# Two of four batches through expert-sorted tiles in a mixture-of-experts kernel

**Profile.** The page is one execution under the profiler, slowest core; times in us unless marked ns, Lnnn a source line. Parts: engine busy times, 40 slices in busy tenths (PEclk is TensorE's granted clock), DMA queues, the critical chain, the costliest instruction groups (busy, mean ns, idle before and its releaser), DMA issues.

```text
span 195.7 us, 2986 instructions
## 1 busy us (share of the span) xinstructions
PE 169.4 (87%) x1082; PEld 144.3 (74%) x1082; DVE 120.3 (61%) x386; ACT 81.6 (42%) x131; POOL 38.7 (20%) x46
## 2 busy tenths in 40 slices
PE   1259749375999999999899999998999999999992
PEld 1128517163998888898797978997988998989992
DVE  2869967689246866868484566958335638142433
ACT  3051750118337252329555443278461333343420
POOL 0623600663007122420050022620000200000000
PEclk9999997955699999999999999999999999999999
DMA  5990000000000000000100000001000000100001
GB/s 185 299 374 4 0 0 0 2 3 0 0 0 0 3 2 0 0 5 10 44 3 0 0 0 3 0 0 55 3 0 0 3 0 0 55 3 0 0 0 54
DMA packets 2557, 5.44 MB, mean 28 GB/s; under 512 B 240, under 2 KB 1264, under 8 KB 2288
## 3 DMA queue, kind: packets, MB, share of 16 engines
q1 hardware_dynamic: 2112, 4.87, 6.5%
q10 hardware_dynamic: 432, 0.40, 1.2%
HBM read 4.22 MB, written 1.05 MB: 27 GB/s over the span
## 4 chain that ended last, share of the span: by engine, by line
PE 71%; DVE 13%; ACT 6%; issue 4%; POOL 3%; DMA 2%; DVEq 0%; ACTq 0%; POOLq 0%
PE y L582 29%; PE hid L544 9%; PE hid L548 8%; PE hid L545 8%; PE sc_a L647 2%; DVE xn L388 2%; ACT prob L330 2%; DVE score L447 2%; POOL rstd L261 2%; DMA xin<-in_x 2%; PE turn_b L600 2%; DVE rowmax L451 1%; ACT L311 1%; PE turn_b L632 1%; DVE rowsum L455 1%
## 5 line engine op out<-in xcount | busy, mean ns | idle before, releaser
L582 PEld LDWEIGHTS y<-wdn,silu 128*128 128x128 f32 x576 | 69.9, 193 | 3.1 <-issue 0.8
L582 PE MATMUL y<-wdn,silu 128*128 128x128 f32 x576 | 70.9, 277 | 0.0
L311 ACT ACTIVATE silu<-hid 128x512 f32<-128x512 f32 x72 | 42.3, 599 | 48.8 <-PE hid L548 46.1
L517 DVE SCALAR_TENSOR_TENSOR x<-y,comb,x 128x128 f32<-128x128 f32 x128 | 35.9, 343 | 34.7 <-PE y L582 34.5
L544 PE MATMUL hid<-x2t_hi,wup_hi 128*128 128x512 f32 x72 | 32.9, 456 | 3.9 <-ACT silu L311 3.9
L548 PE MATMUL hid<-x2t_lo,wup_hi 128*128 128x512 f32 x72 | 29.3, 407 | 0.0
L545 PE MATMUL hid<-x2t_hi,wup_lo 128*128 128x512 f32 x72 | 29.1, 405 | 0.0
L272 POOL TENSOR_TENSOR score<-score,rowmax 128x512 f32<-128x512 f32 (+1 forms) x15 | 17.3, 1152 | 37.4 <-DVE rowmax L451 37.4
L544 PEld LDWEIGHTS hid<-x2t_hi,wup_hi 128*128 128x128 f32 x72 | 14.1, 196 | 8.2 <-ACT silu L311 5.0
L260 POOL TENSOR_SCALAR vareps<-mv 128x4 f32<-128x4 f32 x8 | 1.8, 230 | 76.7 <-DVE mv L383 76.7
L548 PEld LDWEIGHTS hid<-x2t_lo,wup_hi 128*128 128x128 f32 x72 | 14.1, 195 | 3.3
(11 more groups left out here) (107 smaller groups left out, 203.0 us busy)
## 6 DMA issues: line engine op xcount, KB each, us to landing
wup<-in_w_up_t SPq DMA_DIRECT2D x1, 1152.0 KB, 8.4
wdn<-in_w_down_t SPq DMA_DIRECT2D x1, 1152.0 KB, 11.1
xin<-in_x SPq DMA_DIRECT2D x4, 256.0 KB, 8.5
out<-x SPq DMA_DIRECT2D x4, 256.0 KB, 2.0
msk<-in_mask SPq DMA_DIRECT2D x1, 256.0 KB, 8.8
cst<-in_query_in SPq DMA_DIRECT2D x1, 142.5 KB, 3.4
value_s<-in_value_in ACTq DMA_DIRECT2D x1, 132.0 KB, 3.6
rows_s<-in_rows_in ACTq DMA_DIRECT2D x1, 132.0 KB, 6.2
```

The lines of the kernel that those rows point to most:

```text
L311: nc.scalar.activation(silu[:, n % RING], hid[n % FC][:, :], ACT.Silu).then_inc(silu_ready, 1)
L517: last = nc.vector.scalar_tensor_tensor(x2[:, b, j], y[k % 2][:, j * D:(j + 1) * D], comb[:, b % 2, j, e - 1:e], x2[:, b, j], ALU.mult, AL ...
L582: last = nc.tensor.matmul(y[k % 2][:, j * D:(j + 1) * D], silu[:, (FC * k + c) % RING, j * P:(j + 1) * P], weight(wdn, c0 + c), start=(c = ...
```

**Timings so far.**

| what | value |
|---|---|
| time, median of 3 runs | 197.72 us (197.5 to 199.49) |
| the profiled execution: time, span | 197.82 us, 195.7 us |
| TensorE matmul busy | 169.4 us (87% of the span), 1082 instructions |
| VectorE busy | 120.3 us (61%) |
| ScalarE busy | 81.6 us (42%) |
| GpSimd busy | 38.7 us (20%) |
| mean granted TensorE clock | 0.956 |
| DMA packets | 5.44 MB |
| chain that ended last, by engine | TensorE 71%, VectorE 13%, ScalarE 6%, issue 4% |

**Task.**

```python
x = x + xattn(layernorm(x), ctx, ctx, mask, Wq, bq, Wk, bk, Wv, bv, Wo, bo)
xt = layernorm(x).reshape(-1, D)
probs = softmax(xt @ router_w.T + router_b)
top_vals, top_idx = top_k(probs, 2)
top_vals = top_vals / sum(top_vals)
combine = sum(one_hot(top_idx, E) * top_vals[..., None], axis=1)
h = einsum('td,efd->tef', xt, w_up)
y = einsum('tef,edf->ted', silu(h), w_down)
out = einsum('ted,te->td', y, combine)
out = out + shared_down(silu(shared_up(xt)))
x = x + out
```

**Patch.** Batches 2 and 3, and the shared expert of all batches, stay dense: 20 pairs in place of 36. For batches 0 and 1 the 2048 choices of row and expert are sorted by expert. TensorE counts the choices with a triangular matrix, VectorE turns the counts into the place of each choice and the expert of each of 23 tiles of 128 places, and GpSimd scatters the rows (128 features, target index, weight) into DRAM with 16 indirect DMAs. The tiles are read back, four to a step (a quad); SyncE copies each tile's expert weights within SBUF, at an offset from a register, into a ring of three quads. A step transposes the rows of one quad, makes the up products of the quad before and the down products of the one before that, all in float32; VectorE weighs the outputs and GpSimd scatters them to DRAM with one indirect DMA a tile. At the end they are read back and added to the rows. The attention's slots are laid out anew; shared pairs of batches 0 and 1 stand in slots 14 and 20, seven pairs of batch 2 in slots 28 to 40, the steps of the tiles in slots 42 to 49, and the other eleven pairs behind them. The up and down weights now lie side by side in one tile, and the sum of input and output bias is written over the input.

```diff
+SPARSE = 2
+NBJ = SPARSE * NT
+NTOK = NBJ * P
+TILES = (TOPK * NTOK + E * (P - 1)) // P
+QUAD = 4
+QUADS = -(-TILES // QUAD)
+WRING = 3
+ROW = D + 2
+R_IDX, R_W = D, D + 1
+S_TRI, S_ORDER, S_THR, S_TILE, S_IDX = 0, ROW, ROW + E * E, ROW + E * E + E, ROW + E * E + E + TILES
+
+SLOT_OF = [
+    dict(stats=0, rstd=0, apply=0, xt=0, xcopy=1, q=3, qhi=2, qlo=2, score=[3, 3, 4, 4], evac=[3, 4, 5, 6],
+         shift=[3, 4, 5, 6], exp=[3, 4, 5, 6], rowsum=[5, 6, 7, 7], rsum=7, rspread=7, rturn=8, rcopy=9,
+         pt=[6, 6, 7, 8], ptcopy=[4, 5, 6, 7], pv=8, ot=8, xb=7, wo=9, x2=9, rstd2=9, apply2=9, x2t=10, x2hi=11,
+         x2lo=10, logit=11, top=11, tanh=11, weigh=11, twin=12),
+    dict(stats=1, rstd=1, apply=2, xt=3, xcopy=4, q=7, qhi=6, qlo=7, score=[8, 8, 8, 9], evac=[8, 8, 9, 10],
+         shift=[8, 8, 9, 10], exp=[10, 11, 11, 11], rowsum=[12, 12, 12, 12], rsum=12, rspread=12, rturn=13, rcopy=13,
+         pt=[12, 13, 14, 14], ptcopy=[12, 13, 14, 14], pv=15, ot=15, xb=11, wo=16, x2=16, rstd2=16, apply2=17,
+         x2t=17, x2hi=17, x2lo=17, logit=18, top=18, tanh=18, weigh=18, twin=18),
+    dict(stats=10, rstd=10, apply=15, xt=18, xcopy=18, q=19, qhi=19, qlo=19, score=[20, 20, 21, 21],
+         evac=[20, 20, 21, 21], shift=[20, 20, 21, 21], exp=[20, 21, 21, 22], rowsum=[21, 21, 22, 22], rsum=22,
+         rspread=22, rturn=23, rcopy=23, pt=[22, 22, 23, 23], ptcopy=[22, 22, 23, 23], pv=24, ot=24, xb=19, wo=25,
+         x2=25, rstd2=25, apply2=26, x2t=26, x2hi=26, x2lo=26, logit=27, top=27, tanh=27, weigh=27),
+    dict(stats=17, rstd=17, apply=24, xt=27, xcopy=27, q=28, qhi=28, qlo=28, score=[29, 29, 30, 30],
+         evac=[29, 29, 30, 31], shift=[29, 29, 30, 31], exp=[31, 31, 31, 31], rowsum=[32, 32, 32, 32], rsum=33,
+         rspread=33, rturn=34, rcopy=34, pt=[32, 33, 33, 34], ptcopy=[32, 33, 33, 34], pv=35, ot=35, xb=33, wo=36,
+         x2=36, rstd2=36, apply2=37, x2t=38, x2hi=38, x2lo=38, logit=39, top=40, tanh=40, weigh=40),
+]
 
 
 UP_HI, UP_LO = [2, 2, 9], [2, 10, 14]
...
-VALUES_PRODUCT, VALUES, ROUTER = 5, 6, 7
+VALUES_PRODUCT, VALUES, ROUTER, SORTING = 5, 6, 7, 13
 BLOCK_KEYS = [0, 13, 19]
-
-SLOTS = UP0 + 2 * (NK - 1) + DOWN_LAG + 2
-BEGINS = [0, 0] + [UP0 + SLOTS_OF_BATCH * b - 28 for b in range(2, B)]
+RANK = 20
+SCATTER = [21, 23, 24, 26]
+STEP0 = 42
+STEPS = QUADS + 2
+COMBINE = [66, 72]
+
+PAIRS = [(b, 0) for b in range(SPARSE)] + [(b, e) for b in range(SPARSE, B) for e in range(NE)]
+NK = len(PAIRS)
+UP_AT = [14, 20] + [28 + 2 * i for i in range(7)] + [STEP0 + STEPS + 2 * i for i in range(NK - 9)]
+DOWN_AT = [slot + 3 for slot in UP_AT]
+ADD_AT = [slot + 4 for slot in UP_AT]
+SLOTS = ADD_AT[-1] + 1
+PAIR_OF_BATCH = [[q for q, (b, e) in enumerate(PAIRS) if b == batch] for batch in range(B)]
+
+
+def y_use(q):
+
+    return q if q == 0 else q + 1
+
+
+RANK_USE = 1
...
+def quad_tiles(s):
+
+    return range(QUAD * s, min(QUAD * (s + 1), TILES))
...
-        wup, wup_hi, wup_lo = (sb(n, [D, WCUT, NU * P // WCUT], t) for n, t in (("wup", F32), ("wup_hi", F32R), ("wup_lo", F32R)))
-        wdn = sb("wdn", [P, WCUT, NU * D // WCUT])
+        wall = sb("wall", [P, NE, 2 * F])
+        wup_hi, wup_lo = (sb(n, [D, NE, F], F32R) for n in ("wup_hi", "wup_lo"))
...
+        xs = nc.dram_tensor("xs", [TILES * P, ROW], F32).ap()
+        ys = nc.dram_tensor("ys", [TOPK * NTOK + TILES * P, D], F32).ap()
...
-            sp.dma_start(wup[:, :, :], w_up_t).then_inc(in_up, 16)
+            sp.dma_start(wall[:, :, 0:F], w_up_t.rearrange("d c (e f) -> d (c e) f", f=F)).then_inc(in_up, 16)
             sp.dma_start(msk[:, :, :, :], mask.rearrange("b a (p j) k -> p (b a) j k", j=NT)).then_inc(in_mask, 16)
-            sp.dma_start(wdn[:, :, :], w_down_t).then_inc(in_down, 16)
+            sp.dma_start(wall[:, :, F:2 * F], w_down_t.rearrange("p c (e f) -> p (c e) f", f=F)).then_inc(in_down, 16)
             for b in range(2, B):
                 sp.dma_start(xin[:, b], x[b].rearrange("(p j) d -> p j d", j=NT)).then_inc(in_x[b], 16)
-            for b in range(B):
-                sp.wait_ge(summed, NE * (b + 1))
+            sp.dma_start(srt[:, :, :], pick_const[TILES * P:, :].rearrange("(a p) c -> p a c", p=P)).then_inc(in_sort, 16)
+            sp.dma_start(xs.rearrange("(p r) c -> p (r c)", p=P),
+                         pick_const[0:TILES * P, :].rearrange("(p r) c -> p (r c)", p=P)).then_inc(rows_cleared, 16)
+
+            sp.wait_ge(tile_ready, 1)
+            sp.wait_ge(in_up, 16)
+            sp.wait_ge(in_down, 16)
+            _, start_of = nc.values_load_multi_w_load_instructions(tile_w[0:1, 0:TILES], engines=[mybir.EngineType.SP],
+                                                                   min_val=0, max_val=(E - 1) * 2 * F)
+            experts = wall[:, 1:NE].rearrange("p e f -> p (e f)")
+
+            def tile_weights(s):
+                if s >= WRING:
+                    sp.wait_ge(gdown_done, s - WRING + 1)
+                for i, t in enumerate(quad_tiles(s)):
+                    sp.dma_start(wt[:, s % WRING, i], experts[:, bass.ds(start_of[t], 2 * F)]).then_inc(in_wt[s], 16)
+
+            for s in range(WRING):
+                tile_weights(s)
+            sp.wait_ge(rows_sent, 16 * SPARSE * TOPK * NT)
+            for s in range(QUADS):
+                tiles = quad_tiles(s)
+                sp.dma_start(xg[:, tiles[0]:tiles[-1] + 1],
+                             xs[tiles[0] * P:(tiles[-1] + 1) * P, :].rearrange("(t p) c -> p t c", p=P)).then_inc(in_xg[s], 16)
+            for s in range(WRING, QUADS):
+                tile_weights(s)
+            sp.wait_ge(y_sent, 16 * TILES)
+            for b in range(SPARSE):
+                for c in range(TOPK):
+                    first = c * NTOK + b * NT * P
+                    sp.dma_start(yg[:, b, c], ys[first:first + NT * P, :].rearrange("(j p) d -> p j d", p=P)).then_inc(in_yg[b], 16)
+
+            def store(b):
                 sp.dma_start(out[b].rearrange("(p j) d -> p j d", j=NT), x2[:, b]).then_inc(out_stored, 16)
+
+            for b in range(SPARSE, B - 1):
+                sp.wait_ge(summed, y_use(PAIR_OF_BATCH[b][-1]) + 1)
+                store(b)
+            for b in range(SPARSE):
+                sp.wait_ge(combined, b + 1)
+                store(b)
+            sp.wait_ge(summed, y_use(PAIR_OF_BATCH[B - 1][-1]) + 1)
+            store(B - 1)
             sp.wait_ge(out_stored, 16 * B)
 
...
+            def send_rows(b, c):
+
+                if (b, c) == (0, 0):
+                    pool.wait_ge(row_ready, 1)
+                    pool.wait_ge(rows_cleared, 16)
+                    pool.wait_ge(sort_ready, 1)
+                if c == 0:
+                    pool.wait_ge(wcol_ready, b + 1)
+                else:
+                    pool.wait_ge(twin_ready, b + 1)
+                for j in range(NT):
+                    n = (b * TOPK + c) * NT + j
+                    nc.gpsimd.indirect_dma_start(xs, bass.IndirectOffsetOnAxis(ap=row_of[:, n:n + 1], axis=0),
+                                                 xrow[:, b, c, j], None).then_inc(rows_sent, 16)
+
+            def send_y(s):
+
+                pool.wait_ge(gy_ready, s + 1)
+                for t in quad_tiles(s):
+                    nc.gpsimd.indirect_dma_start(ys, bass.IndirectOffsetOnAxis(ap=xg[:, t, R_IDX:R_IDX + 1].bitcast(I32), axis=0),
+                                                 xg[:, t, 0:D], None).then_inc(y_sent, 16)
+
...
+                for n in range(SPARSE * TOPK):
+                    if slot == SCATTER[n]:
+                        send_rows(*divmod(n, TOPK))
+                if 0 <= slot - STEP0 - 2 < QUADS:
+                    send_y(slot - STEP0 - 2)
...
+            def turned_rows(s):
+                act.wait_ge(gt_done, s + 1)
+                if s >= 2:
+                    act.wait_ge(gup_done, 2 * (s - 1))
+                n = len(quad_tiles(s)) * P
+                nc.scalar.activation(xgt[:, s % 2, 0:n], turn_a[:, 0:n], ACT.Copy).then_inc(gt_copied, 1)
+
+            def sparse_silu(s):
+                for half, src in enumerate((sc_a, sc_b)):
+                    act.wait_ge(gup_done, 2 * s + half + 1)
+                    if s >= 2 and half == 0:
+                        act.wait_ge(gdown_done, s - 1)
+                    n = min(2, len(quad_tiles(s)) - 2 * half)
+                    nc.scalar.activation(hsp[:, s % 2, 2 * half:2 * half + n],
+                                         src[:, 0:n * F].rearrange("p (i c t) -> p i c t", i=n, c=FC),
+                                         ACT.Silu).then_inc(gsilu_ready, 1)
 
...
+            def setup_sorting():
+                dve.wait_ge(in_sort, 16)
+                nc.vector.tensor_copy(tri[:, :], srt[:, 0, 0:P])
+                nc.vector.tensor_copy(xrow[:, :, :, :, R_IDX].bitcast(I32),
+                                      sort_const(S_IDX, SPARSE * TOPK * NT).rearrange("p (b c j) -> p b c j", b=SPARSE, c=TOPK)).then_inc(sort_ready, 1)
+
+            def sort_const(at, n):
```

(163 more changed lines are left out.)

128 lines of the change are left out of this document (75 added, 53 removed).

**Forecast.** TensorE was to bound the kernel once dense experts run, the attention chain of batches 0 and 1 before 50 us. Steady pairs from 98 us, then 23, 8, 31, 37, 3 and 2 us gave 202 us, range 190 to 217.

**Outcome.** The edit cost 12.3% of the run time.

The changed kernel takes 222.36 us (median of 4 runs, 220.5 to 223.8) against 197.61 us before: the ratio is 1.1235, with a 95% interval of 1.1113 to 1.1356. It is slower by 24.8 us.

What follows compares the result with a forecast made beforehand.

Steps and rivals of the forecast that it cites:

- the time at which steady pairs begin: End of the front, at batch 2's first pairs: dense pairs were to run steadily from about 98 us.
- the seven pairs with batch 3's attention: Right after the front: seven pairs at 23 us and an estimated 8 us of batch 3's attention among them.
- the tiles and the last pairs: Late stretch: 23 tiles, some 26 us of TensorE, 31 us with refills of their weights; then eleven pairs, 37 us.
- the end: Behind the last eleven pairs: 3 us, before 2 us more from span to time.
- batch 1's choices at 65 us: In the front: batch 1's choices of experts estimated at 65 us, from row sums begun at 46.5 us in the kernel before.
- the ranking: Behind batch 1's choices: a dozen small, dependent VectorE steps, done at 70 us.
- batch 2's scores, softmax and second norm: Front, behind the sorting of the choices: these stages, partly at half clock, were to be done at 90 us.
- the scatters: GpSimd issues twelve ahead of batch 2's second root, at a guessed 1 to 1.5 us each, adding some 5 us.
- slow first pairs: Where dense pairs start again behind the front: cold first pairs were to add 3 us.

**Why the prediction was wrong.**

The direction was as forecast, and so was the reason given: the time is lost between 43 us and batch 2's first pair, because the pairs that were removed had covered the attention of the later batches. The size was not: 202 us with 190 to 217 was predicted, 222.4 us measured. The terms that failed are the time at which steady pairs begin (98 us, 111.5 measured) and the seven pairs with batch 3's attention (31 us, 40.5 measured).

**The main cause.** The removed pairs gave back little, and the sorted part cost more than that. The change removes 16 pairs of 3.3 us, 53 us of TensorE. With them left out of the kernel before, in its own slots and with nothing sorted, the time fell from 198.1 to only 175.3 us, 22.8 us. TensorE's busy time fell by 41.0 us there (169.4 to 128.4) and its idle time grew by 17.7 us. The other 12 of the 53 us went into TensorE's remaining work, which took longer at a mean granted clock of 0.89 in place of 0.96; this split is an estimate, as 53 us is one. In the slots of the changed kernel the same 20 pairs, with nothing sorted, took 190.7 us, so that 7.4 us were won. The sorted part then added 31.7 us, to 222.4 us. From the other side: three more copies of each of the two shared pairs, 20 us of TensorE added in the same stretch, made the changed kernel 1 us longer (223.5 us).

**Where the two parts lie.** The removed pairs stood early, where without them TensorE waits for attention. By 111.5 us the kernel before had done 14 pairs, with TensorE busy for 65.4 of the last 68.5 us; the changed kernel had done 2, with 38.5 us busy at a mean clock of 0.70. The tiles stand late by their slots: their rows were on hand by 119 us at the latest, and the first step began at 151.9 us. From 111.5 to 180.6 us TensorE had 8.9 us of idle time to take them up; no run set the steps earlier. The stretch from 152.0 to 180.6 us is theirs, but for one dense pair's down product of 2.0 us. Against the changed kernel with the sorted part left out, the change costs 3.9 us up to batch 2's transposed rows (102.9 to 106.8 us) and 26.8 us behind them. From 111.5 us on the kernel before still needed 84.2 us for 22 pairs, 3.83 each with the end of batch 2's attention and batch 3's among them. The changed one needed 108.5 us: four pairs fewer (-15.3 us), some 26.6 us of steps, and 81.9 us for 18 pairs, 13 us longer than at that pace.

**Right in the main: the tiles and the last pairs.** 26 us of TensorE were reckoned from the halves of a pair's down product, 31 us with refills of the weights. The steps took some 26.6 us, the stretch of 28.6 us less the dense down product. The windows show 11.4 us of up products, 11.3 us of down products and 3.4 us of transposes, which overlap in the records, and TensorE waited 1.8 us ahead of the fourth quad's up products, for which the ring is first refilled. The eleven pairs behind the steps and the end were put at 37 and 3 us (eleven pairs of 3.3 us would be 36) and took 39.4 us.

**Wrong: when steady pairs begin.** 98 us was predicted, 111.5 us measured; this is the larger term, 13.5 us. It was added up from batch 1's choices at 65 us, 5 us for the ranking, 20 us for batch 2's scores, softmax and second norm, 5 us for the scatters and 3 us for slow first pairs. Most of the miss is the first of these: the choices came at 73.5 us, 8.5 us late. Batch 1's row sums began 2.4 us later than in the kernel before (48.9 and 46.5 us), behind two comparisons of 2.20 us on VectorE. Then ScalarE made a load of an activation table (1.28 us) and a shared pair's silu (1.08 us) ahead of batch 1's last transposed probabilities. The sum named none of these; the rest of the 8.5 us was not split up. The ranking ended at 80.9 us, after 7.4 us in place of 5. From there batch 2's transposed rows took 25.9 us, close to 20 + 5, but by luck: the scatters took 1.3 us of it, and the stages the other 24.6, with a shared pair's down product at half clock between them (3.62 us, 1.95 at full clock). The first pair began 4.7 us behind the rows, not 3.

**Wrong: seven pairs with batch 3's attention.** 31 us was predicted, 40.5 us measured, with TensorE busy 34.6 us at a mean clock of 0.92. Seven pairs did not cover one attention in any layout that was run. With an earlier hand-over and these pairs pulled 8 us forward, the first began at 103.7 instead of 111.5 us, TensorE then waited 7.1 us for batch 3's softmax, and the time was 219.8 us.

**Wrong in part: the scatters.** One takes 0.96 us and 0.30 us to the next, within the guess of 1 to 1.5 us, but their cost to the end was put at 5 us. With the first twelve scatters no longer ahead of batch 2's second root the kernel took 221.4 us, 1 us less: the root's input came only 1.3 us before the queue was free. The chain of waits books some 15 us on them (88.4 to 103.5 us), because it follows GpSimd's own queue back.

**The clock.** TensorE was granted 0.50, its lower level of 1.2 GHz, from 40 to 55 us, behind five microseconds in which it was busy for 1.2, and again for parts of the time up to 140 us. In the kernel before it rose between 50 and 55 us, with TensorE busy for all five, and stayed up. The Trainium skill, "TensorE: Matmul & The Clock Gate", section "What's actually happening", says that the slow state is the default and that activity releases it. The rise agrees; the default does not show here, as both traces read 1.00 for the first 28 us, with TensorE busy for half of them. What the clock alone costs was not measured.

**What stays open.** The same 20 pairs with nothing sorted took 175.3 us in the slots of the kernel before, 190.7 us in those of the changed kernel, and 183.7 us in slots that hand over between the attentions as early as before. So 7.0 of these 15.4 us are slots. The other 8.4 us may be slots still, or the weights that lie side by side, and were not told apart. The place of the weights does not show in steady pairs: near the end one pair follows the other by 3.17 us both in the run of 175.3 and in that of 183.7 us. With the sorted part in, the better slots gave 221.0 us, nothing that can be told from 222.4. If the parts simply added, the sorted part's 31.7 us would outweigh the 22.8 us of the best slots too; such a kernel was not run.

**What to carry to other kernels.**

Before work is taken out, look at what runs under it: count what is done by the time the next stage's inputs are ready, and price removed work by a run that only leaves it out, since here 53 us of TensorE were worth 23 us at most in the layouts run. New work is dear or nearly free by its place: six pairs, 20 us, added where TensorE waits cost 1 us, 27 us of tiles behind it cost all they are. And an engine that the chain of waits names is tested by the input of the instruction that it holds up, which here had lain ready for 1.3 us and not for 15.

**What the runs showed of the hardware.**

An indirect scatter of 128 rows kept GpSimd for 0.96 us, with 0.30 us between two. Those of the tiles' outputs, 64 KB each, landed in DRAM 2.2 us after their issue (median of 23). The Trainium skill, "DMA: Bandwidth & Descriptors", section "Anatomy of one DMA — SWDGE (gpsimd) path", puts the fixed part of a DMA on GpSimd's queue at about 2.0 us; the 2.2 us agree.

Two comparisons of 128x32 on VectorE took 2.20 us in one place and 0.29 us in another, in the same kernel:

```profile
45.59 2.20 DVE L641 TENSOR_TENSOR hot_s<-cst,topi 128x32 f32<-128x32 f32 x2
...
46.69 1.05 POOL L384 TENSOR_TENSOR kblk_hi<-kt_hi,cst 128x512 fp32r<-128x512 f32 x1
```

```profile
112.34 0.29 DVE L641 TENSOR_TENSOR hot<-cst,topi 128x32 f32<-128x32 f32 x2
```

In the slow place GpSimd ran operations of 128x512 from 45.5 to 48.7 us, in the fast one it was idle. That the two engines hold each other up was not tested alone.
